# First attention of a fused four-layer kernel: value products in fp32 with channels on the output partitions

## The diff under test

The high and low fp16 halves of the probabilities and of the tokens go; both stay fp32. A unit is now two neighbouring windows of all four images (before: four windows of two images). The values become the weights of the product, so that the result has channels on its partitions; each of the 16 matmuls has 64 columns and fills a 32-partition group. Eight more, of 128 columns, multiply the probabilities by a block of ones and put each head's sum on all partitions of its channels. Bank 6 holds two units, so the reciprocal and the division act once per two units, on 128x256. The transposes back and their copy by ScalarE go. The scores of a unit are issued in two halves, with the value products of unit u-3 (before: u-4) between them.

```diff
-        phi = [A[2][:, 2048 + i * CH:2048 + (i + 1) * CH].bitcast(F16) for i in range(2)]
-        plo = [A[2][:, 3072 + i * CH:3072 + (i + 1) * CH].bitcast(F16) for i in range(2)]
-        vhi = [side[:, i * NVX // 2:(i + 1) * NVX // 2].bitcast(F16) for i in range(2)]
-        vlo = [side[:, (2 + i) * NVX // 2:(3 + i) * NVX // 2].bitcast(F16) for i in range(2)]
+        vx = [side[:, 0:NVX], A[2][:, 2048:2048 + NVX]]
+        vone = side[:, NVX:NVX + 2 * C]
+        rec = [A[0][:, 4 * CH + i * CH // 2:4 * CH + (i + 1) * CH // 2] for i in range(2)]
...
-            def scores(u):
+            def scores(u, odd):
+                if odd:
+                    pe.wait_ge(sem("a_half"), u + 1)
+                elif u >= 2:
                     pe.wait_ge(sem("a_add"), u - 1)
...
+                for b in (odd, 2 + odd):
+                    r = slice(b * C, (b + 1) * C)
                     for w2 in range(2):
...
-                mm.then_inc(sem("a_sc"), 1)
+                mm.then_inc(sem("a_sc" if odd else "a_half"), 1)
...
             def values(u):
-                pe.wait_ge(sem("a_te"), 2 * (u + 1))
-                pe.wait_ge(sem("a_pl"), u + 1)
-                if u >= 1:
-                    pe.wait_ge(sem("a_ot"), 2 * u)
-                for g in range(2 * NPAIR):
...
-                    nc.tensor.matmul(o, hi, vh[:, 2 * p:2 * p + 2, b, hp, :], start=True, stop=False)
-                    nc.tensor.matmul(o, hi, vl[:, 2 * p:2 * p + 2, b, hp, :], start=False, stop=False)
-                    mm = nc.tensor.matmul(o, lo, vh[:, 2 * p:2 * p + 2, b, hp, :], start=False, stop=True)
+                pe.wait_ge(sem("a_te"), u + 1)
...
+                if u >= 2 and u % 2 == 0:
+                    pe.wait_ge(sem("a_ot"), u // 2)
...
+                for w2 in range(2):
+                    o = p % 2 * 2 * N + w2 * N
+                    for hp in range(2):
+                        for b in range(B):
+                            nc.tensor.matmul(bank[6][b * C:(b + 1) * C, o:o + N], v[:, 2 * p + w2, b, hp, :],
+                                             t[:, b, hp, w2 * N:(w2 + 1) * N], start=(hp == 0), stop=(hp == 1))
+                o = (2 + p % 2) * 2 * N
+                for hp in range(2):
+                    for b in range(B):
+                        mm = nc.tensor.matmul(bank[6][b * C:(b + 1) * C, o:o + 2 * N], vone[:, hp * C:(hp + 1) * C],
+                                              t[:, b, hp, :], start=(hp == 0), stop=(hp == 1))
...
-            for u in range(UNITS + B + 1):
+            for u in range(UNITS + 4):
...
-                    scores(u)
+                    scores(u, 0)
...
-                if b == 0 and w >= 2:
-                    turn_back(w - 2)
-                if 4 <= u < UNITS + 4:
-                    values(u - 4)
+                if 3 <= u < UNITS + 3:
+                    values(u - 3)
+                if u < UNITS:
+                    scores(u, 1)
...
         def attn_scalar(act):
...
-                    nc.scalar.activation(phi[v % 2], psum[:, 4 * CH:6 * CH], ACT.Copy).then_inc(sem("a_te"), 1)
                     nc.scalar.activation(pt[v % 2], psum[:, 4 * CH:6 * CH], ACT.Copy).then_inc(sem("a_te"), 1)
...
         def attn_vector(dve):
...
+                if 3 < u < UNITS + 3 and u % 2 == 0:
...
                     dve.wait_ge(sem("a_pv"), v + 1)
+                    nc.vector.reciprocal(rec[half], bank[6][:, CH // 2:CH]).then_inc(sem("a_rec"), 1)
...
+                    nc.vector.tensor_tensor(to, num, den, ALU.mult).then_inc(sem("a_ot"), 1)
...
         def attn_gpsimd(pool):
...
-                    nc.gpsimd.tensor_tensor(plo[v % 2], pt[v % 2], phi[v % 2], ALU.subtract).then_inc(sem("a_pl"), 1)
```

More of the change, by code:

```diff
@@ L134, in build @@
         idx_i = arena[:, 0:S].bitcast(I32)
-        NO = 2 * 2 * (HD + 1)
-        NVX = NWX * B * HEADS * (HD + 1)
+        NVX = NWX * B * 2 * C
         onehot = [A[1 + i][:, 0:S // 2].bitcast(mybir.dt.bfloat16) for i in range(2)]
-        tab3 = side[:, 2 * NVX + B * CH:2 * NVX + B * CH + 3 * HEADS].bitcast(mybir.dt.bfloat16)
+        tab3 = side[:, 4352:4352 + 3 * HEADS].bitcast(mybir.dt.bfloat16)
         qt = [A[0][:, (2 + i) * CH:(3 + i) * CH] for i in range(2)]
-        ot = [A[0][:, (4 + i) * CH:(5 + i) * CH] for i in range(2)]
+        rec = [A[0][:, 4 * CH + i * CH // 2:4 * CH + (i + 1) * CH // 2] for i in range(2)]
         oT = [A[0][:, (6 + i) * CH:(7 + i) * CH] for i in range(2)]
@@ L161, in cols @@
             return small[:, used[0] - n:used[0]]
-        a_mx, a_rec, a_rest = cols(4 * 16), cols(2 * 32), cols(2 * HEADS)
+        a_mx, a_rest = cols(4 * 16), cols(2 * HEADS)
         f_c, f_m64, f_mk, f_m8, f_l8, f_neg, f_part, f_sum, f_r = (cols(n) for n in (32, 64, 64, 8, 8, 1, 1, 1, 1))
@@ L253, in in_windows, with heads, projected @@
             return t.rearrange("p (w y x) -> p y w x", y=WS, x=WS)
-        def split(u):
-            w, i = divmod(u, B)
-            return w, i // 2, i % 2
+        def heads(t, hp):
+            return t.rearrange("p (g q r) -> p g q r", q=4, r=2 * HD)[:, :, 0:4:3, hp * HD:(hp + 1) * HD]
+        def projected(u):
+            return NCH - 1 if u == UNITS + 3 else u // NPAIR - 2 if u % NPAIR == 0 and u >= 2 * NPAIR else None
         def attn_tensor(pe):
@@ L279, in queries @@
                 elif w < 3:
-                    pe.wait_ge(sem("a_vl"), 2 * w)
+                    pe.wait_ge(sem("a_vh"), 2 * w)
                 else:
@@ L301, in tokens @@
                 mm.then_inc(sem("a_v"), 1)
-            def scores(u):
-                w, half, pair = split(u)
-                if u >= 2:
+            def scores(u, odd):
+                w, p = divmod(u, NPAIR)
+                if odd:
+                    pe.wait_ge(sem("a_half"), u + 1)
+                elif u >= 2:
                     pe.wait_ge(sem("a_add"), u - 1)
@@ L309, in scores @@
                     pe.wait_ge(sem("a_bias_sb"), 4)
-                if u % B == 0:
+                if p == 0 and not odd:
                     pe.wait_ge(sem("a_qe"), w + 1)
@@ L314, in scores @@
                 k = km[w % 2].rearrange("p (w c) -> p w c", w=NWX)
-                for p2 in range(2):
+                for b in (odd, 2 + odd):
+                    r = slice(b * C, (b + 1) * C)
                     for w2 in range(2):
[L317 to L321, removed]
-                mm.then_inc(sem("a_sc"), 1)
+                        wx = 2 * p + w2
+                        mm = nc.tensor.matmul(bank[2 * (u % 2) + b // 2][w2 * N:(w2 + 1) * N, b % 2 * HEADS * N:(b % 2 + 1) * HEADS * N],
+                                              qt[w % 2][r, wx * N:(wx + 1) * N], k[r, wx, :], start=True, stop=True)
+                mm.then_inc(sem("a_sc" if odd else "a_half"), 1)
             def turn(u):
@@ L326, in turn @@
                 if u >= 1:
-                    pe.wait_ge(sem("a_te"), 2 * u)
-                for g in range(2 * NPAIR):
+                    pe.wait_ge(sem("a_te"), u)
+                for g in range(2 * B):
                     mm = nc.tensor.transpose(bank[4 + g // 4][:, g % 4 * 128:(g % 4 + 1) * 128], sc[u % 4][:, g * 128:(g + 1) * 128], ident)
@@ L332, in values @@
             def values(u):
-                w, half, pair = split(u)
-                pe.wait_ge(sem("a_te"), 2 * (u + 1))
-                pe.wait_ge(sem("a_pl"), u + 1)
-                pe.wait_ge(sem("a_vl"), 2 * (w + 1))
-                if u >= 1:
-                    pe.wait_ge(sem("a_ot"), 2 * u)
[L339 to L344, removed]
-                    nc.tensor.matmul(o, hi, vh[:, 2 * p:2 * p + 2, b, hp, :], start=True, stop=False)
-                    nc.tensor.matmul(o, hi, vl[:, 2 * p:2 * p + 2, b, hp, :], start=False, stop=False)
-                    mm = nc.tensor.matmul(o, lo, vh[:, 2 * p:2 * p + 2, b, hp, :], start=False, stop=True)
+                w, p = divmod(u, NPAIR)
@@ new lines, in values @@
+                pe.wait_ge(sem("a_te"), u + 1)
+                if p == 0:
+                    pe.wait_ge(sem("a_vh"), 2 * (w + 1))
+                if u == 0:
+                    pe.wait_ge(sem("a_vx0"), 5)
+                if u >= 2 and u % 2 == 0:
+                    pe.wait_ge(sem("a_ot"), u // 2)
+                v = vx[w % 2].rearrange("p (w b hp c) -> p w b hp c", w=NWX, b=B, hp=2)
+                t = pt[u % 2].rearrange("p (b hp n) -> p b hp n", b=B, hp=2)
+                for w2 in range(2):
[4 more added lines that the diff above has]
+                                             t[:, b, hp, w2 * N:(w2 + 1) * N], start=(hp == 0), stop=(hp == 1))
@@ L349, in values, with project @@
+                o = (2 + p % 2) * 2 * N
[3 more added lines that the diff above has]
+                                              t[:, b, hp, :], start=(hp == 0), stop=(hp == 1))
                 mm.then_inc(sem("a_pv"), 1)
-            def turn_back(w):
+            def project(w):
                 if w + 2 < NCH:
-                    pe.wait_ge(sem("a_vl"), 2 * (w + 3))
```

(97 more changed lines are left out.)

## What the kernel has to compute

```python
qkv = xh @ w_qkv.T                      # xh: layer norm of x, channels last
q, k, v = ...                           # each (256 windows, 4 heads, 64 tokens, 8)
attn = jnp.einsum('whnd,whmd->whnm', q, k) * hd ** -0.5 + bias[None]
attn = softmax(attn, axis=-1)
out = jnp.einsum('whnm,whmd->whnd', attn, v)
out = out.reshape(...) @ w_proj.T + b_proj
```

## The kernel as it stood

| what | value |
|---|---|
| PE, DVE, ACT, POOL busy in the whole span | 561.1, 434.2, 358.9, 340.6 us |
| PE, DVE, ACT, POOL busy of the 40 us from 100 to 140 us | 32.14, 34.30, 30.79, 31.64 us, granted clock 0.91 |
| one chunk (four units) in the loop: the bias addition that the chain of waits shows at 108.97 us and again at 130.40 us | 21.43 us |
| L562, POOL, fp16 low part of the probabilities, one per unit | 2140 ns |
| L439, ACT, fp16 high part, one per unit | 1023 ns |
| L524, DVE, reciprocal 64x16, two per unit | 252 ns each |
| L530, DVE, division (multiply) 64x128, two per unit | 288 ns each |
| L491, DVE, low part of the tokens, two per chunk | 732 ns each |
| L537, DVE, residual addition, one per chunk | 750 ns |
| L283, L288 and L363, PE, queries, keys and projection, one of each per chunk at the high clock | 0.97, 0.97 and 0.94 us |
| value products of one unit, 24 matmuls, from 118.46 us on | 0.87 us |

### Its profile

How to read it: one execution, slowest core, us unless ns; L and a number is a source line. 1 busy time by engine, 2 the same in 40 slices (tenths; PEclk the granted TensorE clock), 3 DMA queues, 4 the chain that set the end, 5 groups by cost and what they waited for, 6 DMA issues and landing times.

```text
span 764.2 us, 12648 instructions
## 1 busy us (share of the span) xinstructions
PE 561.1 (73%) x5227; PEld 317.1 (42%) x5227; DVE 434.2 (57%) x703; ACT 358.9 (47%) x487; POOL 340.6 (45%) x230
## 2 busy tenths in 40 slices
PE   6698978777868556049864953797389937999865
PEld 3465655555633522013352533545122313445353
DVE  2658897888727664900666588344897510000674
ACT  5328686777646517103760677155233610001770
POOL 3519787778724157404414755060186610111410
PEclk9659798999779669569966996699589978999967
DMA  9800000000000001950000000006910099300002
GB/s 364 319 9 2 2 2 2 2 1 2 2 0 1 1 0 35 208 134 1 1 1 1 1 0 1 1 1 106 277 57 1 10 193 193 70 3 2 1 1 111
DMA packets 6249, 40.44 MB, mean 53 GB/s; under 512 B 913, under 2 KB 913, under 8 KB 4113
## 3 DMA queue, kind: packets, MB, share of 16 engines
q1 hardware_dynamic: 6192, 39.64, 19.8%
HBM read 13.97 MB, written 2.10 MB: 21 GB/s over the span
## 4 chain that ended last, share of the span: by engine, by line
PE 47%; DVE 20%; ACT 10%; issue 7%; DMA 6%; SPq 6%; POOL 2%; DVEq 0%; ACTq 0%; POOLq 0%
PE psum L1472 9%; PE psum L189 4%; DMA arena<-xn 3%; PE psum L197 3%; SPq L808 3%; PE psum L824 3%; ACT rs L220 3%; SPq L1454 2%; PE psum L329 2%; PE psum L1232 2%; DVE xn L236 2%; PE psum L269 2%; PE psum L578 2%; PE psum L320 2%; DVE arena L502 2%
## 5 line engine op out<-in xcount | busy, mean ns | idle before, releaser
L236 DVE TENSOR_TENSOR xn<-psum,rs 128x512 f32<-128x512 f32 x56 | 38.7, 690 | 187.3 <-ACT rs L222 187.3
L1472 PE MATMUL psum<-arena,w_sb 128*32 128x512 f16 (+3 forms) x1232 | 76.0, 389 | 15.3 <-DMA arena<-dft_sb 11.3
L562 POOL TENSOR_TENSOR arena<-arena 128x1024 f16<-128x1024 f32 x32 | 68.4, 2139 | 20.1 <-ACT arena L440 19.2
L555 POOL TENSOR_TENSOR arena<-arena,small 128x1024 f32<-128x1024 f32 x32 | 60.9, 1902 | 31.3 <-DVE small L507 31.1
L189 PE MATMUL psum<-x_sb,ep 128*128 128x512 f32 x128 | 68.7, 630 | 6.0 <-DMA x_sb<-in_x 6.0
L214 ACT ACTIVATE sq<-psum 128x512 f32<-128x512 f32 x64 | 37.6, 587 | 63.6 <-PE psum L189 63.6
L197 PE MATMUL psum<-sq,ep 128*128 128x512 f32 x128 | 66.5, 601 | 1.0 <-ACT sq L214 1.0
L1472 PEld LDWEIGHTS psum<-arena,w_sb 128*32 128x32 f16 x1232 | 36.8, 99 | 54.2 <-issue 15.9
L220 ACT ACTIVATE rs<-psum,ep 128x512 f32<-128x512 f32 x64 | 43.7, 683 | 12.4 <-PE psum L197 12.3
L679 POOL TENSOR_TENSOR arena<-xn,arena 128x512 f16<-128x512 f32 x24 | 27.8, 1157 | 45.9 <-DVE arena L712 45.9
L824 PE MATMUL psum<-arena 128*32 128x512 f32 (+1 forms) x144 | 22.8, 638 | 33.0 <-DMA side<-xn 33.0
(11 more groups left out here) (274 smaller groups left out, 1440.1 us busy)
## 6 DMA issues: line engine op xcount, KB each, us to landing
arena<-xn SPq DMA_DIRECT2D x8, 1024.0 KB, 17.1
arena<-xn SPq DMA_DIRECT2D x9, 520.0 KB, 9.1
dft_sb<-in_dft SPq DMA_DIRECT2D x1, 4608.0 KB, 28.6
arena<-dft_sb SPq DMA_DIRECT2D x7, 537.8 KB, 10.0
arena<-dft_sb SPq DMA_DIRECT2D x7, 535.2 KB, 9.7
w_sb<-in_w SPq DMA_DIRECT2D x9, 256.0 KB, 6.5
lp<-in_late SPq DMA_DIRECT2D x1, 2179.0 KB, 16.6
x_sb<-in_x SPq DMA_DIRECT2D x4, 512.0 KB, 6.0
```

Of the source, the lines that this page charges most:

```text
L236: nc.vector.tensor_tensor(dst(j), src(bank[j % 4]), src(ch(rs, j % 4)), ALU.mult).then_inc(sem("ln_xn"), 1)
L555: nc.gpsimd.tensor_tensor(s, s, a_mx[:, 16 * (u % 4):16 * (u % 4) + 16].unsqueeze(2).to_broadcast([128, 16, N]), ALU.subtract).then_inc(se ...
L562: nc.gpsimd.tensor_tensor(plo[v % 2], pt[v % 2], phi[v % 2], ALU.subtract).then_inc(sem("a_pl"), 1)
L1472: mm = nc.tensor.matmul(bank[4 + j % 4][b * C:(b + 1) * C, first * W:last * W], w[:, (dy * 2 + a) * C:(dy * 2 + a + 1) * C], img[:, y + fi ...
```

## Forecast, written ahead of the run

No engine is full; the first attention is paced mostly by VectorE's order of work and the waits around it. Chunks of 26.4 against 21.43 us give 40 us over eight, less 7 and 9: +24 us, predicted 792 us, 770 to 812.

## On the chip

New time over old: 1.0681, so slower.

The changed kernel takes 816.89 us (814.41 to 820.85, four runs) against 766.74 us for the kernel before in the same comparison: a ratio of 1.0681, 95% interval 1.0596 to 1.0765. It is 50 us slower. The profiled execution took 816.58 us, with a span of 814.8 us and a mean granted clock of 0.824 (before 764.2 us and 0.825). Medians are over all runs of a kernel; in two of the experiments one run of four was slower than the rest (786.82 us with the copy, 826.09 us for the old kernel with its scores last), the ratios leave these out, and the medians without them are 777.96 and 819.73 us.

What follows compares the result with a forecast made beforehand.

Steps and rivals of the forecast that it cites:

- ring: First attention: second half of scores behind value products, which every second unit wait for the division behind addition and maximum, 2.5 us.
- The long reciprocal: VectorE in the first attention: a reciprocal of 256 columns takes about 1.8 us, twice per chunk.
- The fp32 value products: TensorE in the first attention: 48 matmuls at some 35 ns each take 1.5 us, against 0.87 before.
- The steps of a chunk: First attention, from one unit's scores to the next: four steps, together 26.4 us a chunk against 21.43.
- the discount: Taken off the 40 us summed over eight chunks: 7 us and 9 us, leaving +24 us.
- the step with a division: First attention, scores to next scores: 2.5 + 2.2 + 0.2 + 1.5 + 0.55 = 7.0 us.
- division and keys: First attention, scores to next scores: the keys' 1.4 us come before the 7.0 us, giving 8.4 us.
- the two that TensorE paces: First attention: product 1.0, transposes 1.1, ScalarE's copy 1.0, values and scores 2.05; claimed 5.3 and 5.7 us.
- the loss of a chunk: First attention: a chunk goes from 21.43 to 26.4 us, 40 us over eight chunks.
- the overlap: First attention: value products and waits overlap better than added up, 9 us taken off.
- start and drain: First attention's ends: a shorter drain and start, 7 us taken off.

## Looking back

### Why the prediction was right in direction and wrong in size

The prediction was 792 us, 770 to 812; the kernel took 816.89. It named slower, and the cause it named is the one that the runs show. It gave 24 us where there were 50, and the time lies above its range.

**The main cause.** The changed kernel is 50 us slower because the second half of each unit's scores is issued behind the value products, and these wait, every second unit, for a division that VectorE does only behind its addition and maximum. Scores, addition, maximum, (keys,) reciprocal, division, value products and scores again became one ring: a closed loop in which each station waits for the one before it. Moving just the division to the front of VectorE's step, with the same instructions, gave 772.23 us, 44.7 us back of 50. Moving just the scores ahead of the value products gave 776.64 us, 40.3 back. Putting the scores behind the value products in the kernel before, without anything else of the change, cost 55.6 us (820.83 against 765.24). Each of the first two cuts opens the same ring, so their gains are not to be added.

**The long reciprocal: right.** The prediction sized it from two other reciprocals in the trace, 553 ns for 64 columns and 146 ns for one, as about 1.8 us for 256; it measured 1.748 us, with a division of 0.425 us (0.4 forecast). It lies in the ring: with a copy of the same shape in its place (415 ns; the softmax's sums are then not inverted) the kernel took 778.28 us. The Trainium skill (VectorE: DVE Perf Modes, section "First, the fixed hardware budget") says that VectorE's reciprocal is an iterative divide with a repeat count of 8. An estimate from it is that a reciprocal costs several times a copy of the same shape, and the trace agrees: 1748 against 415 ns.

**The fp32 value products: sized a little high.** The forecast was 1.5 us a unit, from the value tokens' matmuls; at the high clock the chain shows 0.65 us for the 32 halves of 64 columns and 0.44 to the start of the scores behind them, 1.1 us. Before, a unit's value products took 0.87 us. The two orders that open the ring keep these products and come to 1.0101 and 1.0162 of the kernel before, so they are not what cost most of the 50 us; in this order they lie in the ring.

**The steps of a chunk: nearly right, before the discount.** Forecast were 7.0 us for the step with a division, 8.4 with division and keys, 5.3 and 5.7 for the two that TensorE paces, 26.4 together. Between bias additions the timeline of the changed kernel has 6.81 (123.33 to 130.14), 8.49 (108.90 to 117.39), 6.12 (130.14 to 136.26) and 5.94 us (117.39 to 123.33), together 27.36. The largest miss among them, 0.8 us, is the step whose queries ran at the low clock. For the two steps that TensorE paces, the terms that the prediction lists (1.0, 1.1, 1.0 and 2.05 us) add up to 5.15 us, not to 5.3 and 5.7; it doesn't say where the rest comes from.

**The steps that failed: the loss of a chunk, and the overlap.** The prediction took a loss of 5.0 us a chunk, 40 us for eight, and took off 9 us for value products and waits that would "overlap better than I add them up", and 7 us for start and drain. In the steady stretch the loss is 6.92 us a chunk, 55.4 us for eight. So three terms were off, and they account for the 26 us that were missing:

- Loss of a chunk, 15.6 us too small. The chunk before was taken as 21.43 us from one pair of rows, where four later residual additions stand 20.50 us apart (129.34, 149.84, 170.34, 190.84 us): 7.4 us over eight chunks. The chunk after was summed to 26.4 us and takes 27.42: 8.2 us.
- Overlap, 9 us too much. No row stood behind it. The stations of the ring follow each other, and their measured sum (27.36 us) is above the forecast one, not below it.
- Start and drain, nearly right. The kernel lost 50.0 us where eight steady chunks would have lost 55.4, so 5.4 us came off, against 7 forecast.

From the 768.13 us that the prediction started from, with 6.92 us a chunk, the 7 us for start and drain and nothing for overlap, the sum gives 816.5 us.

**The clock, which the sum left out.** It priced TensorE's work behind each wait at the high clock. In the changed kernel it often wasn't: with TensorE idle 2.41 us for the division, the queries after it took 2.08 us under a granted clock of 0.54; with 1.08 us idle (the copy in place of the reciprocal) they took 1.12 us under 1.00. Taking 21.3 us of reciprocal out of the ring shortened the attention by 33.9 us; in one chunk 2.67 of 4.27 us were the reciprocals, and the step with these queries, which holds none, gave 1.40. The Trainium skill (TensorE: Matmul & The Clock Gate, section "What's actually happening") describes the lower level as the default that activity releases; these rows agree, since the same product met the half clock behind the longer gap. The length of the last gap doesn't settle it alone, though: the kernel before has its tokens' product once at the low clock and once at the high one, behind waits of 2.19 and 2.18 us. Over the stretches from 100 to 140 and 140 to 180 us the granted clock was 0.87 and 0.87 in the changed kernel, 0.91 and 0.96 with the copy, 0.96 and 1.00 with the division first, and 0.91 and 0.91 in the kernel before. How much of the 50 us is the clock was not separated.

**What stays open.** With the ring opened at the division the changed computation still takes 1.0101 of the kernel before (1.0032 to 1.0170), 21.4 us a chunk against 20.5, though GpSimd's low halves and ScalarE's second copy are gone and TensorE's clock is the higher one (0.96 and 1.00 against 0.91 and 0.91, from 100 to 180 us). Which of TensorE's extra work, the long reciprocal and the remaining waits holds that last per cent was not separated, and both openings together were not tried.

### What to carry to other kernels

When an instruction is moved behind another in one engine's program, write down the closed loop that now goes through it: what it waits for, what that waits for, until the moved instruction comes again. If such a loop closes, add up all its stations at their measured times, take nothing off for overlap that no row shows, and compare that sum, not the engines' busy shares, with the present period, read from several chunks and not from one pair of rows. Here the division, which frees a buffer for TensorE, did better ahead of the addition, which waits for TensorE's next output (44.7 us). A stall that is added to TensorE can be paid a second time, when the matmuls behind it run at the lower clock.

### What the runs showed of the hardware that was not expected

A wait that was longer by 1.33 us went with almost another microsecond on TensorE directly behind it: the queries' fp32 product (two instructions of 128x128 by 128x512) took 2.08 us under a granted clock of 0.54 after 2.41 us idle, and 1.12 us under 1.00 after 1.08 us idle.

The wait just ahead doesn't decide this by itself. In the kernel before, the tokens' product, behind value products that had waited for the division (timeline, PE):

```profile
118.46 0.19 PE L346 MATMUL psum<-side,arena 128*128 128x36 f16 x1 [2.19 <-DVE arena L530]
...
119.27 1.98 PE L299 MATMUL psum<-ep,xn 128*64 128x64 f32 x32
...
139.90 0.18 PE L346 MATMUL psum<-side,arena 128*128 128x36 f16 x1 [2.18 <-DVE arena L530]
...
140.58 1.15 PE L299 MATMUL psum<-ep,xn 128*64 128x64 f32 x32
```

The same product after nearly the same wait took 1.98 us once (granted clock 0.50) and 1.15 us one chunk later (1.00). With the division moved to the front of VectorE's step, it took 1.97 us at 126.24 us under 0.52, though no wait of TensorE in the 20 us before it was longer than 1.22 us.

Fp32 products into four groups of 32 output partitions followed each other closely: 32 instructions of 64 columns took 0.65 us, 20 ns each, less than the tokens' products into 64 partitions in the kernel before (32 in 1.15 us, 36 ns each).
